# Row scalars of the attention layers as extra columns of the value projections, and x1's transposes with head 0's projection and scores moved into the body that makes x1

### Which function is being tuned?

```python
# L0: N=512, 256 -> 128, output is [attention result, h]
h = X @ W                                   # 256 -> 128
e = leaky_relu(h @ a[0] + (h @ a[1]).T, 0.2) + NEG * (1 - adj)
L0 = concat(softmax(e) @ h, h)
# L1: four heads, then an output layer of the same kind, then a feed-forward net
def gat_heads(x, adj, W, a):                # W: [H, F, O], a: [H, 2*O]
    Wh = einsum('bnf,hfo->bhno', x, W)
    f1 = einsum('bhno,ho->bhn', Wh, a[:, :O])
    f2 = einsum('bhno,ho->bhn', Wh, a[:, O:])
    e = leaky(f1[..., :, None] + f2[..., None, :], 0.01), masked by adj
    return softmax(e) @ Wh
h = elu(gat_heads(x, adj, W_heads, a_heads))          # 4 heads x 256
out = elu(gat_heads(h, adj, W_out[None], a_out[None]))
L1 = layernorm(relu(out @ w1 + b1) @ w2 + b2 + out) * gamma + beta
# L2: deg * (x @ Wi + b) + adj @ (x @ Wj)
# L3: attention as in L0, 256 -> 256
x = layernorm(x + L0(x)); x = layernorm(x + L1(x))
x = layernorm(x + L2(x)); x = layernorm(x + L3(x))
```

### Which lines change?

The score vectors, already multiplied into the weights, are no longer an operand of their own. They are stored as extra columns of each projection's weights, high and low part: 2 in w0, wo and w3 (L0, O1, L3), and 8 in front of head 0's columns in wh, for all four heads. The projection of a row tile yields its row scalars too: 130 columns for 128, 258 for 256, and 264 for 256. `scalars`, `scalar_rows` and `rows_turn` go, with VectorE's sums and the copy behind them; small copies (`row_scalars`) out of the projection's bank come instead. The projections V0H, VO and V3 now take a bank for one row tile where they took one for two, and are evicted by 256 columns instead of 512; V0 is done in two halves.

The transposes of x1 (`x1T`), head 0's projection and head 0's scores of graph n+1 are moved from the front of body n+1 to the end of body n, behind the layer norm ln0 that makes x1. Body n+1 begins with head 0's score transposes. The written order of all engines' bodies is changed with it; of that the end of TensorE's body is shown.

```diff
 def stages_of(k):
 
-    return {"pre": ["L0"], "first": HEADS + ["L0", "O1"], "loop": HEADS + ["L0", "L3", "O1"],
-            "last": HEADS + ["L3", "O1"], "end": ["L3"]}[k]
+    return {"pre": ["L0", "H0"], "first": HEADS[1:] + ["L0", "H0", "O1"], "loop": HEADS[1:] + ["L0", "L3", "H0", "O1"],
+            "last": HEADS[1:] + ["L3", "O1"], "end": ["L3"]}[k]
 
 
 def group_before(n, stage):
@@ -54,7 +54,7 @@
     order = stages_of(kind(n))
     if stage != order[0]:
         return n, order[order.index(stage) - 1]
-    return n - 1, ("L0" if kind(n) == "first" else "O1")
+    return n - 1, ("H0" if kind(n) == "first" else "O1")
 
 
...
-NEXT = {"x0T", "f0", "f0_high", "V0", "x0sum", "ln0"} | {f"ln0_{s}" for s in ("stats", "aggr", "var", "out")}
+NEXT = {"x0T", "f0", "V0", "x0sum", "ln0", "x1T", "V0H", "fH"} | {f"ln0_{s}" for s in ("stats", "aggr", "var", "out")}
...
 PE_A = in_turn(
-    "A", ("x1T", 0), ("x1T", 1), "fH", ("V0H", 0), ("V0H", 1), ("V1H", 0), ("V1H", 1), ("V2H", 0), ("T0H", 0),
-    ("T0H", 1), ("V2H", 1), ("V3H", 0), ("V3H", 1), ("x0T", 0), ("x0T", 1), ("T1H", 0), ("T1H", 1), "f0",
-    ("T2H", 0), ("T2H", 1), "V0", ("T3H", 0), ("T3H", 1), "fO", ("VO", 0), ("VO", 1))
+    "A", ("V2H", 0), ("V1H", 0), ("V2H", 1), ("V1H", 1), ("T0H", 0), ("T0H", 1), ("V3H", 0), ("V3H", 1),
+    ("x0T", 0), ("T1H", 0), ("x0T", 1), ("T1H", 1), ("V0", 0), ("V0", 1), ("T2H", 0), ("T2H", 1), ("T3H", 0),
+    ("T3H", 1), ("VO", 0), ("VO", 1), ("x1T", 0), ("x1T", 1), ("V0H", 0), ("V0H", 1), ("V0H", 2), ("V0H", 3),
+    ("VO", 2), ("VO", 3))
 PE_B = in_turn(
...
-        w0, wh, wo = split_sb("w0", KD * D0), split_sb("wh", KD * H * D), split_sb("wo", KH * D)
+        w0, wh = split_sb("w0", KD * (D0 + 2)), split_sb("wh", KD * (2 * H + H * D))
+        wo, w3 = split_sb("wo", KH * (D + 2)), split_sb("w3", KD * (D + 2))
         w1, w2 = split_sb("w1", KD * D), split_sb("w2", KD * D)
-        wi, wj, w3 = split_sb("wi", KD * D), split_sb("wj", KD * D), split_sb("w3", KD * D)
+        wi, wj = split_sb("wi", KD * D), split_sb("wj", KD * D)
...
+        def columns(w, width, at, count):
+
+            return w[:, :].rearrange("p (k c) -> p k c", c=width)[:, :, at:at + count]
...
+            def row_tile_a(n, name, i, dst, at):
+                act.wait_ge(pe_a, PE_A.at(n, (name, i)))
+                act.activation(tiles(dst, D)[:, i, :], a_bank_of(n, (name, i))[:, at:at + D], ACT.Copy)\
+                    .then_inc(act_a, 1)
...
-            def scalars(free, done, n, step, left, s):
-
-                nk, w = WA[s][1:]
-                dst = free(n, step)
-                for i in range(NI):
-                    for k in range(nk):
-                        for part in range(2):
-                            mm = pe.matmul(dst[:, i * 2 * w:(i + 1) * 2 * w],
-                                           tiles(left[part], N)[:, k, i * P:(i + 1) * P], wa_of(s, k),
-                                           start=k == part == 0, stop=k == nk - 1 and part == 1)
-                mm.then_inc(done, 1)
+            def row_tile(free, done, n, name, i, left, nk, right, width):
+
+                rows_times(free(n, (name, i))[:, 0:width], left, nk, right, i).then_inc(done, 1)
 
...
             def x1_turn(n, c):
-                pe.wait_ge(dve_a, DVE_A.at(n - 1, "ln0_out"))
+                pe.wait_ge(dve_a, DVE_A.at(n, "ln0_out"))
                 transposed(free_a, pe_a, n, ("x1T", c), x1, c)
 
-            def scalars_a(n, step):
-                before, left, s = {"fH": (("x1T", 1), xTa, "H"), "f0": (("x0T", 1), xTa, "L0")}[step]
-                if kind(n) == "pre":
-                    pe.wait_ge(prep_dve, len(PREP))
-                pe.wait_ge(dve_a, DVE_A.at(n, before))
-                scalars(free_a, pe_a, n, step, left, s)
-
             def v_head(n, h, m):
-                pe.wait_ge(dve_a, DVE_A.at(n, ("x1T", 1)))
-                half(free_a, pe_a, n, f"V{h}H", m, xTa, KD,
-                     lambda b: wh[b][:, :].rearrange("p (k c) -> p k c", k=KD)[:, :, h * D:(h + 1) * D])
+                pe.wait_ge(dve_a, DVE_A.at(n - 1 if h else n, ("x1T", 1)))
+                if h:
+                    half(free_a, pe_a, n, f"V{h}H", m, xTa, KD,
+                         lambda b: columns(wh[b], 2 * H + H * D, 2 * H + h * D, D))
+                else:
+                    row_tile(free_a, pe_a, n, "V0H", m, xTa, KD, lambda b: columns(wh[b], 2 * H + H * D, 0, 2 * H + D),
+                             2 * H + D)
 
             def t_head(n, h, c):
                 pe.wait_ge(dve_a, DVE_A.at(n, f"h{h}"))
@@ -884,35 +922,19 @@
                 pe.wait_ge(x_loaded, X_LOADS.at(n, "x") * 16)
                 transposed(free_a, pe_a, n, ("x0T", c), x0, c)
 
-            def v_first(n):
+            def v_first(n, m):
+                if kind(n) == "pre":
+                    pe.wait_ge(prep_dve, len(PREP))
                 pe.wait_ge(dve_a, DVE_A.at(n, ("x0T", 1)))
-                dst = free_a(n, "V0")
-                for i in range(NI):
-                    mm = rows_times(dst[:, i * D0:(i + 1) * D0], xTa, KD, lambda b: tiles(w0[b], D0), i)
+                dst = free_a(n, ("V0", m))
+                for i in (2 * m, 2 * m + 1):
+                    mm = rows_times(dst[:, i % 2 * (D0 + 2):(i % 2 + 1) * (D0 + 2)], xTa, KD,
+                                    lambda b: columns(w0[b], D0 + 2, 0, D0 + 2), i)
                 mm.then_inc(pe_a, 1)
 
-            def scalar_rows(n):
-
+            def v_out(n, i):
                 pe.wait_ge(dve_a, DVE_A.at(n, ("T3H", 1)))
-                dst = free_a(n, "fO")[0:4, :]
-                for k in range(KH):
-                    for part in range(2):
-                        mm = pe.matmul(dst, wa_of("O1", k), tiles(hT[part], N)[:, k, :],
-                                       start=k == part == 0, stop=k == KH - 1 and part == 1)
-                mm.then_inc(rows_full, 1)
-
-            def rows_turn(n):
-
-                pe.wait_ge(rows_copied, n + 1)
-                dst = a_bank_of(n, "fO")
-                for i in range(NI):
-                    mm = pe.matmul(dst[:, 4 * i:4 * i + 4], scalar_row[:, i * P:(i + 1) * P], ident[0:4, 0:4],
-                                   start=True, stop=True)
-                mm.then_inc(pe_a, 1)
-
-            def v_out(n, m):
-                pe.wait_ge(dve_a, DVE_A.at(n, ("T3H", 1)))
-                half(free_a, pe_a, n, "VO", m, hT, KH, lambda b: tiles(wo[b], D))
+                row_tile(free_a, pe_a, n, "VO", i, hT, KH, lambda b: columns(wo[b], D + 2, 0, D + 2), D + 2)
 
...
-            def scalars_b(n):
+            def v_last(n, i):
                 pe.wait_ge(dve_b, DVE_B.at(n, ("x3T", 1)))
-                scalars(free_b, pe_b, n, "f3", xTb, "L3")
-
-            def v_last(n, m):
-                pe.wait_ge(dve_b, DVE_B.at(n, ("x3T", 1)))
-                half(free_b, pe_b, n, "V3", m, xTb, KD, lambda b: tiles(w3[b], D))
+                row_tile(free_b, pe_b, n, "V3", i, xTb, KD, lambda b: columns(w3[b], D + 2, 0, D + 2), D + 2)
 
...
                     turn("L0", n, 1)
                     weighted("L0", n, 0)
                     turn("L0", n, 2)
-                if b:
-                    scalars_b(n)
                 if a:
                     t_head(n, 3, 0)
-                    t_head(n, 3, 1)
+                if b:
+                    v_last(n, 0)
                 if pre:
                     weighted("L0", n, 1)
                     turn("L0", n, 3)
                 if b:
+                    v_last(n, 1)
+                if a:
+                    t_head(n, 3, 1)
+                if pre:
+                    weighted("L0", n, 2)
+                if b:
+                    v_last(n, 2)
+                if pre:
+                    weighted("L0", n, 3)
+                if b:
+                    v_last(n, 3)
                     f_rows("L3", n)
-                    v_last(n, 0)
-                if a:
-                    scalar_rows(n)
-                if pre:
-                    weighted("L0", n, 2)
-                if b:
-                    v_last(n, 1)
+                if a:
+                    v_out(n, 0)
+                    v_out(n, 1)
+                if b:
                     turn("L3", n, 0)
-                if a:
-                    rows_turn(n)
-                if pre:
-                    weighted("L0", n, 3)
+                if pre:
+                    x1_turn(n, 0)
                 if b:
                     turn("L3", n, 1)
+                if pre:
+                    x1_turn(n, 1)
+                if b:
                     weighted("L3", n, 0)
+                if pre:
+                    v_head(n, 0, 0)
+                    v_head(n, 0, 1)
+                if b:
                     turn("L3", n, 2)
-                if a:
+                    turn("L3", n, 3)
+                if pre:
+                    v_head(n, 0, 2)
+                    v_head(n, 0, 3)
+                if b:
```

(203 more changed lines are left out.)

567 lines of the change are left out of this document (265 added, 302 removed), and 21 rows, old and new, of tables (ACT_A, DVE_A, DVE_B).

### What did one profiled run look like?

The page is one execution under the profiler, slowest core; times in us unless marked ns, Lnnn a source line. Parts: engine busy times, 40 slices in busy tenths (PEclk is TensorE's granted clock), DMA queues, the critical chain, the costliest instruction groups (busy, mean ns, idle before and its releaser), DMA issues.

```text
span 2017.7 us, 41284 instructions
## 1 busy us (share of the span) xinstructions
PE 1877.2 (93%) x15384; PEld 1800.8 (89%) x15384; DVE 1605.0 (80%) x4506; ACT 1390.4 (69%) x3011; POOL 287.7 (14%) x187
## 2 busy tenths in 40 slices
PE   2899999999999999999999999999999999999856
PEld 2789999999999999999999999999999999999845
DVE  7667878788787978878797887879788787978644
ACT  2577768587776858777685877768587776858512
POOL 2001111120111112011111201111020111102020
PEclk6799999999999999999999999999999999999977
DMA  4000000000000000000000000000000000000000
GB/s 146 11 2 12 1 22 2 22 1 1 22 1 22 2 22 1 2 22 1 22 2 22 1 2 22 2 22 2 22 1 2 22 1 22 1 12 1 1 11 11
DMA packets 22644, 26.24 MB, mean 13 GB/s; under 512 B 1072, under 2 KB 21424, under 8 KB 22320
## 3 DMA queue, kind: packets, MB, share of 16 engines
q1 hardware_dynamic: 22448, 23.60, 3.8%
HBM read 15.21 MB, written 8.39 MB: 12 GB/s over the span
## 4 chain that ended last, share of the span: by engine, by line
PE 78%; DVE 16%; issue 3%; ACT 2%; DMA 0%; POOL 0%; SPq 0%; DVEq 0%; POOLq 0%; ACTq 0%
PE bank L730 50%; PE bank L774 7%; PE bank L835 5%; PE bank L850 4%; DVE work L1368 4%; PE bank L947 3%; PE bank L900 3%; DVE bn_b L1346 2%; PE bank L764 2%; PE bank L799 2%; DVE PT_low L1254 2%; DVE low_top L1235 1%; DVE deg_b L1171 1%; DVE work L1391 1%; DVE hT_low L1277 1%
## 5 line engine op out<-in xcount | busy, mean ns | idle before, releaser
L730 PE MATMUL bank<-VH_high,PT_high 128*128 128x256 f32 x1280 | 375.3, 293 | 18.5 <-DVE PT_low L1254 18.3
L730 PE MATMUL bank<-VH_high,PT_low 128*128 128x256 f32 x1280 | 356.9, 279 | 0.0
L730 PE MATMUL bank<-VH_low,PT_high 128*128 128x256 f32 x1280 | 356.4, 278 | 0.0
L457 ACT ACTIVATE PT_high<-bank 128x512 fp32r<-128x512 f32 x448 | 267.4, 600 | 121.7 <-PE bank L774 103.6
L1254 DVE TENSOR_TENSOR PT_low<-bank,PT_high 128x512 fp32r<-128x512 f32 x448 | 304.4, 685 | 54.2 <-ACT PT_high L457 54.2
L1227 DVE CUSTOM_DVE_ANT_0 GP<-bank,mask 128x512 f32<-128x512 f32 x448 | 298.4, 686 | 47.0 <-issue 32.9
L449 ACT ACTIVATE GP<-GP,shift 128x512 f32<-128x512 f32 x448 | 324.6, 727 | 16.3 <-DVE shift L1238 14.1
L730 PEld LDWEIGHTS bank<-VH_high,PT_high 128*128 128x128 f32 x1280 | 241.7, 189 | 26.3 <-DVE PT_low L1254 23.3
L774 PE MATMUL bank<-ident,GP 128*128 128x128 f32 x1792 | 263.1, 274 | 0.7 <-ACT GP L449 0.6
L730 PEld LDWEIGHTS bank<-VH_low,PT_high 128*128 128x128 f32 x1280 | 241.9, 189 | 0.0
L730 PEld LDWEIGHTS bank<-VH_high,PT_low 128*128 128x128 f32 x1280 | 241.5, 189 | 0.0
(11 more groups left out here) (171 smaller groups left out, 5371.8 us busy)
## 6 DMA issues: line engine op xcount, KB each, us to landing
work<-in_x SPq DMA_DIRECT2D x16, 512.0 KB, 4.7
out_x<-work SPq DMA_DIRECT2D x16, 512.0 KB, 3.2
work<-in_adj SPq DMA_DIRECT2D x1, 1024.0 KB, 5.6
GP<-in_L_gnn_W_heads SPq DMA_DIRECT2D x2, 512.0 KB, 7.0
work<-in_L_gnn_a_heads SPq DMA_DIRECT2D x1, 1024.0 KB, 9.5
GP<-in_L_gnn_W_out SPq DMA_DIRECT2D x1, 1024.0 KB, 11.7
work<-in_L_gnn_W SPq DMA_DIRECT2D x1, 512.0 KB, 12.4
work<-in_L_gnn_w SPq DMA_DIRECT2D x2, 256.0 KB, 9.2
```

Of the source, the lines that this page charges most:

```text
L457: act.activation(PT[0][:, i % T_RING, :, :], T_bank[i % T_RING][:, :] .rearrange("p (j n) -> p j n", n=P), ACT.Copy).then_inc(high_done, 1)
L730: mm = pe.matmul(dst, left(a), right(b), start=first and m == 0, stop=last and m == 2)
```

### How long did it take before?

| | before |
|---|---|
| time, median of 3 | 2020.4 us (2018.45 to 2020.75) |
| profiled execution, its own time | 2019.51 us |
| span in its trace | 2017.7 us |
| TensorE matmuls busy | 1877.2 us, 93% of the span, 15384 instructions |
| TensorE weight loads busy | 1800.8 us, 89% |
| VectorE busy | 1605.0 us, 80% |
| ScalarE busy | 1390.4 us, 69% |
| GpSimd busy | 287.7 us, 14% |
| mean granted TensorE clock | 0.97 |

### What did the forecast say?

TensorE was taken to set the pace; losing 18.5 us per image it falls to about 96, VectorE reaches 99.5, and 6% lost gives 106. Saving 168 us over 15 intervals plus 4 at the ends gives 1848 us, range 1785 to 1915.

### Did it help?

Slower: a run takes 6.8% more time than it did.

The changed kernel takes 2158.0 us (median of 4 runs, 2156.35 to 2158.6) against 2020.5 us of the kernel before, run beside it: a ratio of 1.0682, with a 95% interval of 1.0669 to 1.0696. It is 137.5 us slower. The forecast was 1848 us.

A forecast was written before the change was run, and what follows sets the result against it.

The forecast's parts named there:

- TensorE set the pace before: Steady work: TensorE is busy 117.1 of 120 us, VectorE 100.5, ScalarE 88.6; one image takes 117.2 us.
- What the removed matmuls were worth: Scalar matmuls on xTa, xTb and hT and small row transposes: their removal takes 18.5 us per image off TensorE.
- added columns are nearly free: Projections of 264 for 256, 258 for 256, 130 for 128 columns: 480 more per image cost about 0.15 us.
- The small VectorE operations: VectorE's dropped copy and scalar steps against fourteen small copies and split operations: about 1.3 us up per image, to 99.5.
- Two engines near 96 and 100 us lose 6% to each other: TensorE and VectorE hand tiles back and forth and won't overlap fully: 6% lost, 106 us per image.
- counter-case: New order with x1's transposes and head 0 on two banks idles both engines 20 us a body: about 2065 us; slower 0.07.

### Why was the prediction wrong?

**The main cause.** The new order of the body leaves TensorE idle while layer norms and softmax steps go hand to hand between VectorE, GpSimd and ScalarE. Count as work each matmul at its usual distance from start to start, and as lost all other time of TensorE. Then the lost time per image rose from 4.8 to 21.4 us, more than the change freed. Of the 16.6 us of new loss 14.2 lie between the body's start and the neighbour sums of layer L2. A kernel with the order moved alone, on the old scalar matmuls and two-row-tile banks, waits 9.4 us in this stretch; the changed kernel waits 10.3 and the kernel before 1.3. The clearest piece is the chain from the feed-forward net through two layer norms to x2, the input of L2: before, it took 20.9 us and TensorE had 19.1 us of other work to do beside it; in the new order it takes 24.3 us beside 14.6 us of work. When the gamma multiplication and the second norm's statistics and output in that chain were cut to a quarter, the changed kernel gained 78.5 us (2158.0 to 2079.5) and the kernel before 23.6 us (2020.5 to 1996.9).

**That TensorE set the pace before: right.** It lost 4.8 of 117.6 us per image, and leaving out 32 of the scalar matmuls per image without touching the order brought 54 us (2020.5 to 1966.2).

**What the removed matmuls were worth: the sign right, the term too large.** The forecast summed recorded durations, 254 ns for a matmul of 4 columns, to 18.5 us per image, and took them off TensorE's busy time. But that busy time isn't the sum of the records: they add up to 4381 us in the kernel before, and their union is the 1877.2 us of the profile. The scalar matmuls of 4 columns start 110 ns apart, each recorded as 0.25 us long, so they overlap. Leaving out half of the scalar matmuls gave 106 ns for each, 3.4 us per image where their distances sum to 4.5. The whole change takes 8.6 us of work out of each image, 112.8 to 104.2. The Trainium skill, in "TensorE: Matmul & The Clock Gate", section "Back-to-back issue gap", says that in a stream of weight loads and matmuls the distance between two matmuls is set by both, pipelined, and gives about 81 ns at 128 columns as measured. This trace agrees that the distance is nearer to the price than the duration; its own distance, 112 ns at 128 columns as at 4, is the one that counts here. With 8.6 us per image and no new loss the forecast would have been 15 x 8.6 = 129 us of gain, some 1890 us: too hopeful, but on the same side.

**That added columns are nearly free: right.** In O1's projection matmuls of 258 columns start 119 to 121 ns apart, and those of 256 columns that they replace started 117 ns apart.

**The small VectorE operations: nearly right in size, and VectorE no limit by its busy time.** VectorE's busy time rose by 34 us over the span, 2.1 us per image, against 1.3 forecast; VectorE is busy for 76% of the span, less than the 80% of before.

**"Two engines near 96 and 100 us lose 6% to each other": the step that failed.** The forecast put TensorE at 96 us and VectorE at 99.5 us per image, turned their overlap into a flat percentage and so had 106 us per image; measured are 125.5, of which 21.4 are lost. The loss isn't a share of the busy times, it is a matter of which work stands beside which chain. The written order of all engines was changed, and the forecast didn't follow any chain through the new one. As its counter-case, with 7%, it named 20 us of idleness per body, from x1's transposes and head 0's projection and scores, which wait within the body for the layer norm, and from their row-tile banks. The size came out (21.4 us lost), but by luck: at these steps TensorE hardly waits (once, for 0.26 us, in the ten middle bodies), and the part of the body that holds them lost 4.6 us against 2.3 before. The idleness lies in the other part, at steps that the forecast didn't name. The total of this case, 120 us and 2065, came out too low, as it set the 20 us on VectorE's 99.5 us, where TensorE alone has 104.2 us of work.

**The clock, which the forecast left out.** In each body of the changed kernel the granted clock falls from 2.4 to 1.2 GHz for 6.8 us. In the body looked at it fell during the wait for x2, in 6 us of which TensorE had worked 2.09; in the next 6 us it did 36 matmuls, and then 54 at full clock. TensorE has work in 5.6 of the 6.8 us on average and does it at half speed, so this costs about 2.8 us per image, an estimate from these figures. The kernel before has no such stretch between 123 and 1891 us. The half clock follows from the waits and makes long ones dearer: shortening one norm by 2.0 us of VectorE time per image gave 2.7 us.

**Rivals that fell.** That VectorE's norm takes 3.40 us instead of 1.38 beside GpSimd's addition of beta is true, but with that addition put back to its old place the kernel took 2155.4 us, 2.6 less: the wait for x2 fell from 2.62 to 0.60 us, and the transposes of x3, the input of L3, waited 1.88 us, much as in the kernel before (1.6). That the order could be mended by moving head 3's softmax steps behind x2's transposes was my own theory, and it fell: 2173.5 us, with 10.2 us at half clock per body.

**A rival that fell in part.** That the row-tile banks alone are to blame is not borne out inside the changed kernel, where the waits at them are 0.3 to 0.7 us each. But the columns aren't free of blame in any order. With the columns alone, in the order of before as I arranged it, the kernel took 2191.9 us, 129 us per image, most clearly lost at the body's front, where three of head 0's four row tiles waited 1.2 to 2.5 us. So each half of the change loses time by itself, and the two losses don't add up.

**What stays open.** 55 of the 137.5 us are tied by the two cuts to the time of one chain. The rest of the first part's loss is placed by the traces, and its waits come with the order alone, but no run undid it piece by piece. The 20 us ahead of the first neighbour sums weren't taken apart. Whether the columns would pay in a third order wasn't tried, so it isn't shown that an order exists in which this change gains.

### What carries over to other kernels?

Price a removed matmul by the distance from its start to the next one's start, not by its recorded duration, and take that as the most it gives: here 110 ns against 254, and half of the scalar matmuls gave 3.4 us per image where their distances sum to 4.5. When a change rewrites the order of a pipelined body, take each serial chain in turn and compare its length with the work that the limiting engine has beside it in the new order; here a chain of 24.3 us beside 14.6 us of work lost 7.8 us more than before, nearly all that the removed matmuls gave. To find which chain is exposed, make the same cut in it in both kernels and compare the gains, for mending one wait alone may only move it.

### What did the runs show of the hardware?

Busy time isn't conserved work on TensorE. The change removed 1152 matmuls, but the engine's matmul busy time fell by only 34 us, 29 ns for each. Recorded matmuls overlap (records of 4381 us make 1877.2 us of busy time before), so a dense stream still looks busy where one is left out; and those at half clock are recorded longer (0.41 us for 130 columns, 0.27 to 0.28 at full clock). The Trainium skill, in "Perfetto Trace Analysis", section "Identifying the Most-Contended Engine", advises the busy share of the weight loads, beside the share of peak arithmetic, over that of the matmuls to judge how close TensorE is to its limit. Here both busy shares tell the same, 89% to 81% and 93% to 85%, and in the 6 us that were mostly at half clock both were at the full 6.00 of 6 us, with 36 matmuls done instead of 54.

A VectorE operation on 4 elements per partition took 2.38 us instead of 0.16 while GpSimd multiplied by gamma for 2.39 us. It happens in both kernels, and the order decides which VectorE operations are caught: before, one of this kind per image, for 1.98 us, and in the changed kernel two, for 1.28 and 2.38 us. The Trainium skill, in "SBUF — State Buffer", section "SBUF: two separate sides", calls the port pair that the two share "an **exclusive lock**, not a bandwidth split", held for the whole instruction. The trace agrees: the two end within 0.02 us of each other (592.64 + 2.38 and 592.61 + 2.39).

Waits can cost half of their own length again: two of 2.23 and 2.62 us, close together, were followed by 6.8 us at half clock. TensorE had work in 5.4 of them, so they lose some 2.7 us more. With the addition of beta put back, 2.0 us of waiting went from there and 1.9 us came up elsewhere, and most bodies had two stretches of 3.4 us instead of one of 6.8. From one image's neighbour sums to the next that kernel takes 125.9 to 126.2 us with two such stretches between and 124.6 to 125.0 with one, so each costs some 1.3 us.
